# Two attention blocks on one chip: TensorE waits for each bank's last reader alone, and every engine's steps stand in a new written-out order

### What does this kernel compute?

```python
xn = layernorm(x)                               # (16, 512, 128)
x + causal_attention(xn) + local_transformer(xn)
# causal_attention: 16 heads of 64, logits (q k^T + bias) / 64, softmax, @ Wo + bo

def layer(x, ...):                              # twice; 8 heads of 64
    h = shift_token(x)                          # half of the channels from the row before
    q, k, v = split(h @ wqkv, 3)
    q, k = rotary_xpos(l2norm(q) * qs, l2norm(k) * ksc)
    x = x + local_attention(q, k, v) @ wo       # windows of 64, with the window before
    h = layernorm(shift_token(x)) * lg + lb
    a, g = split(h @ w1 + b1, 2)
    return x + (a * gelu(g)) @ w2 + b2
```

### What was edited?

The waits of TensorE in the local transformer: for each bank of PSUM the program now keeps which semaphore its last reader raises and to what count, and a step waits for that one alone (`bank_read`, `bank_written`) in place of all readers of the bank. Waits that others imply (`hT_lo` in a projection, `v_out` in `weigh_values`) are gone. Those left are put in another order, so that another semaphore than before comes last and rides on the matmul.

The order: the slot loops of all five engines are written out as lists in a new order, with the same steps and the same arithmetic. More local steps are placed in the last head pairs of the causal part, among them, on TensorE, `input_T(3)`, `project_k(2)` and `k_T(1)`. Of the 20 filler matmuls of the end, 8 stand after `mlp_T(7)` and 12 after `second(7)`; before, the two groups stood around `mlp_T(7)`. The diff shows TensorE's part, and one turn of its list and of VectorE's.

```diff
@@ -765,32 +769,34 @@
 
             def local(b, p, place):
 
-                here = (p, place) if b == B else None
-                if here == (0, 1):
+                here = (b, p, place)
+                if here == (2, 0, 0):
                     input_T(0)
-                elif here == (0, 2):
+                elif here == (2, 0, 2):
                     project_q(0)
-                elif here == (0, 5):
+                elif here == (2, 0, 5):
                     project_k(0)
-                elif here == (1, 0):
+                elif here == (2, 1, 0):
                     input_T(1)
-                elif here == (1, 2):
+                elif here == (2, 1, 1):
+                    q_T(0)
                     project_v(0)
-                elif here == (1, 3):
-                    q_T(0)
+                elif here == (2, 1, 3):
                     project_q(1)
-                elif here == (1, 5):
+                elif here == (2, 1, 4):
                     project_k(1)
-                elif here == (1, 7):
+                elif here == (2, 1, 7):
                     k_T(0)
-                elif here == (2, 4):
+                elif here == (2, 2, 4):
                     input_T(2)
                     scores(0)
                     project_q(2)
-                elif here == (3, 4):
+                elif here == (2, 3, 4):
                     project_v(1)
-                elif here == (3, 8):
+                    input_T(3)
+                    project_k(2)
                     q_T(1)
+                    k_T(1)
 
             def keep_busy(n):
 
@@ -1749,61 +2185,59 @@
     ps_q, ps_k, ps_v, ps_mlp, ps_s, ps_t, ps_o = bank[0], bank[1], bank[1], bank[6], bank[4:6], bank[2:4], bank[7]
     hT_hi, hT_lo, qkr, qT, kT, v, vm, L, PT, OT = (w.get(n) for n in ("hT_hi", "hT_lo", "qkr", "qT", "kT", "v", "vm", "L", "PT", "OT"))
     mask, ident_r, wo4 = w["mask"], w["ident_r"], w["wo4"]
-    written = w["written"]
+    written, read_by = w["written"], w["read_by"]
 
     def project(g, k, ps):
 
         l, r = g // NT, g % 2
-        if g % NT == 0:
+        if g % NT == 0 and k == 0:
             pe.wait_ge(att[f"w_lo{l}"], 2)
-        pe.wait_ge(att["hT_lo"], g + 1)
         w_hi, w_lo = w["w_hi"][l], w["w_lo"][l]
         nc.tensor.matmul(ps[:], hT_hi[:, r, :], w_hi[k], start=True, stop=False)
         nc.tensor.matmul(ps[:], hT_lo[:, r, :], w_hi[k], start=False, stop=False)
         return nc.tensor.matmul(ps[:], hT_hi[:, r, :], w_lo[k], start=False, stop=True)
 
-    def first_bank_read():
-
-        pe.wait_ge(att["hT_lo"], written["hT"])
-        pe.wait_ge(att["q_squared"], written["q"])
-        pe.wait_ge(att["q_products"], written["q"])
-
-    def second_bank_read():
-
-        pe.wait_ge(att["k_squared"], written["k"])
-        pe.wait_ge(att["k_products"], written["k"])
-        pe.wait_ge(att["v_out"], written["v"])
+    def bank_read(n):
+
+        reader, count = read_by.get(n, (None, 0))
+        if count > 0:
+            pe.wait_ge(att[reader], count)
+
+    def bank_written(n, reader):
+
+        written[reader] = written.get(reader, 0) + 1
+        read_by[n] = (reader, written[reader])
 
     @steps
     def input_T(g):
 
         if g == 0:
             pe.wait_ge(w["causal"]["logits"], 8 * HP * B)
+        bank_read(0)
         pe.wait_ge(att[f"hs{g % TT}"], shifted_count(g % TT) * (g // TT + 1))
-        first_bank_read()
         nc.tensor.transpose(ps_q[:, 0:P], hs[:, g % TT, :], ident[:]).then_inc(att["hT_done"], 1)
-        written["hT"] += 1
+        bank_written(0, "hT_lo")
 
     @steps
     def project_q(g):
 
-        first_bank_read()
+        bank_read(0)
         project(g, 0, ps_q).then_inc(att["q_done"], 1)
-        written["q"] += 1
+        bank_written(0, "q_products")
 
     @steps
     def project_k(g):
 
-        second_bank_read()
+        bank_read(1)
         project(g, 1, ps_k).then_inc(att["k_done"], 1)
-        written["k"] += 1
+        bank_written(1, "k_products")
 
     @steps
     def project_v(g):
 
-        second_bank_read()
+        bank_read(1)
         project(g, 2, ps_v).then_inc(att["v_done"], 1)
-        written["v"] += 1
+        bank_written(1, "v_out")
 
     def rotated_T(g, k):
         for n in range(FC):
@@ -1814,19 +2248,17 @@
     def q_T(g):
 
         pe.wait_ge(att["q_rotated"], 2 * (g + 1))
-        pe.wait_ge(att["qT_out"], written["qT"])
-        pe.wait_ge(att["PT_out0"], written["probs_T_even"])
+        bank_read(2)
         rotated_T(g, 0).then_inc(att["qT_done"], 1)
-        written["qT"] += 1
+        bank_written(2, "qT_out")
 
     @steps
     def k_T(g):
 
         pe.wait_ge(att["kr"], g + 1)
-        pe.wait_ge(att["kT_out"], written["kT"])
-        pe.wait_ge(att["PT_out1"], written["probs_T_odd"])
+        bank_read(3)
         rotated_T(g, 1).then_inc(att["kT_done"], 1)
-        written["kT"] += 1
+        bank_written(3, "kT_out")
 
     @steps
     def scores(g):
@@ -1842,8 +2274,8 @@
             nc.tensor.matmul(ps_s[a][:].rearrange("p (k j) -> p k j", k=FC), same,
                              mask[row, min(t, 1), :].unsqueeze(1).to_broadcast([row.stop - row.start, FC, P]),
                              start=True, stop=False, skip_group_check=True)
+        pe.wait_ge(att["kT_out"], g + 1)
         pe.wait_ge(att["qT_out"], g + 1)
-        pe.wait_ge(att["kT_out"], g + 1)
         if g == 0:
             pe.wait_ge(w["s_fill"], 1)
         pe.sem_inc(w["gate_pe"], 1)
@@ -1865,19 +2297,17 @@
     def probs_T_even(g):
 
         pe.wait_ge(att["probs_even"], g + 1)
-        pe.wait_ge(att["qT_out"], written["qT"])
-        pe.wait_ge(att["PT_out0"], written["probs_T_even"])
+        bank_read(2)
         probs_T(g, 0)
-        written["probs_T_even"] += 1
+        bank_written(2, "PT_out0")
 
     @steps
     def probs_T_odd(g):
 
         pe.wait_ge(att["probs_odd"], g + 1)
-        pe.wait_ge(att["kT_out"], written["kT"])
-        pe.wait_ge(att["PT_out1"], written["probs_T_odd"])
+        bank_read(3)
         probs_T(g, 1)
-        written["probs_T_odd"] += 1
+        bank_written(3, "PT_out1")
 
     @steps
     def weigh_values(g):
@@ -1885,12 +2315,10 @@
         t = g % TT
         if g == 0:
             pe.wait_ge(w["s_fill"], 3)
-        pe.wait_ge(att["v_out"], g + 1)
-        pe.wait_ge(att[f"vm{t}"], (32 if t > 0 else 16) * (g // TT + 1))
-        pe.wait_ge(att["OT_out"], written["weighed"])
-        pe.wait_ge(att["x_out"], written["wo"])
+        bank_read(7)
         for a in range(2):
             pe.wait_ge(att[f"PT_out{a}"], g + 1)
+        pe.wait_ge(att[f"vm{t}"], (32 if t > 0 else 16) * (g // TT + 1))
         for k in range(FC):
             for half in range(2):
                 for a in range(2):
@@ -1900,17 +2328,16 @@
                                             PT[:, a, k, q], start=True, stop=True)
                     if k == FC - 1 and half == 1:
                         last.then_inc(att[("pv_even", "pv_odd")[a]], 1)
-        written["weighed"] += 1
+        bank_written(7, "OT_out")
 
     @steps
     def project_out(g):
 
-        pe.wait_ge(att["OT_out"], written["weighed"])
-        pe.wait_ge(att["x_out"], written["wo"])
+        bank_read(7)
         for k in range(FC):
             last = nc.tensor.matmul(ps_o[:, 0:D], OT[:, k, :], wo4[:, g // NT, k, :], start=(k == 0), stop=(k == FC - 1))
         last.then_inc(att["wo_done"], 1)
-        written["wo"] += 1
+        bank_written(7, "x_out")
 
     @steps
     def mlp_T(p):
@@ -1929,14 +2356,13 @@
         l, r = p // PAIRS, p % 2
         w1_hi, w1_lo, hT_hi, hT_lo = w["w1_hi"], w["w1_lo"], w["mT_hi"][:, r, :], w["mT_lo"][:, r, :]
         if j == 0:
-            pe.wait_ge(mlp["w_lo"], l + 1)
+            if p % PAIRS == 0:
+                pe.wait_ge(mlp["w_lo"], l + 1)
             pe.wait_ge(mlp["hT_lo"], p + 1)
         elif hidden_bank(p, j) == hidden_bank(p, j - 1):
             pe.wait_ge(mlp["H"], 3 * p + j)
-        elif j == 1:
-            first_bank_read()
         else:
-            second_bank_read()
+            bank_read(hidden_bank(p, j))
         ps_j = bank[hidden_bank(p, j)]
         for part, ps in ((1, ps_j[0:CH[j], 0:2 * P]), (0, ps_j[0:CH[j], 2 * P:4 * P])):
             col = slice(part * HID + j * P, part * HID + j * P + CH[j])
@@ -1971,45 +2397,215 @@
                                         w["w2"][0:rows, p // PAIRS, j, :], start=(j == 0), stop=(j == 2))
         last.then_inc(mlp["y_done"], 1)
 
+    @steps
     def keep_busy(n):
 
-        for _ in range(n):
+        for _ in range((8, 12)[n]):
             nc.tensor.matmul(ps_s[1][:, 0:P], ident[:], ident[:], start=True, stop=True)
 
     def run():
-        for s in range(SLOTS):
-            project_out(tile(s - 3, 1))
-            k_T(tile(s - 2, 1))
-            project_q(tile(s - 1, 1))
-            hidden(pair(s - 4), 1)
-            scores(tile(s - 2, 1))
-            probs_T_even(tile(s - 2, 0))
-            probs_T_odd(tile(s - 2, 0))
```

(440 more changed lines are left out.)

393 lines of the change are left out of this document (359 added, 34 removed).

### Where does the old version spend its time?

The page is one execution under the profiler, slowest core; times in us unless marked ns, Lnnn a source line. Parts: engine busy times, 40 slices in busy tenths (PEclk is TensorE's granted clock), DMA queues, the critical chain, the costliest instruction groups (busy, mean ns, idle before and its releaser), DMA issues.

```text
span 369.5 us, 9726 instructions; the slowest of 8 cores (365.2 to 369.5 us)
## 1 busy us (share of the span) xinstructions
PE 342.6 (93%) x3198; PEld 268.2 (73%) x3198; DVE 267.1 (72%) x700; ACT 287.6 (78%) x812; POOL 237.7 (64%) x311
## 2 busy tenths in 40 slices
PE   8979999999999999988988889999999999988795
PEld 8757677777777777656766667887778778776695
DVE  3565786666666666668798899888889988885242
ACT  2398878888888888875478789898989999897541
POOL 1389765483464534558899887788797778682201
PEclk9998999999999999999999999999999999999699
DMA  3896400000000160010013020030203002120100
GB/s 69 195 229 146 123 1 2 3 0 2 3 0 3 45 160 4 4 57 12 11 27 72 15 46 7 16 66 18 59 16 68 20 9 52 26 64 17 28 16 14
DMA packets 24476, 15.93 MB, mean 43 GB/s; under 512 B 13087, under 2 KB 21611, under 8 KB 24427
## 3 DMA queue, kind: packets, MB, share of 16 engines
q1 hardware_dynamic: 24251, 15.25, 17.6%
q10 hardware_dynamic: 176, 0.07, 0.1%
HBM read 9.13 MB, written 0.55 MB: 26 GB/s over the span
## 4 chain that ended last, share of the span: by engine, by line
PE 69%; DVE 9%; ACT 8%; issue 6%; DMA 4%; POOL 2%; SPq 1%; DVEq 0%; ACTq 0%; POOLq 0%
PE banks L877 10%; PE banks L855 9%; PE banks L833 8%; PE banks L1854 4%; PE banks L1899 4%; PE banks L1970 3%; PE banks L1861 3%; PE banks L901 3%; PE banks L738 3%; PE banks L739 3%; PE banks L740 3%; ACT f_L L1422 2%; DMA f_causal_L<-in_L_attn_Wv 2%; PE banks L1911 2%; PE banks L1842 2%
## 5 line engine op out<-in xcount | busy, mean ns | idle before, releaser
L388 POOL TENSOR_SCALAR f_causal_L<-f_causal_L,rinv 128x128 f32<-128x128 f32 (+3 forms) x128 | 65.3, 532 | 56.1 <-DVE rinv L684 56.0
L494 ACT ACTIVATE f_causal_L<-f_causal_L,nmax 128x256 f32<-128x256 f32 (+3 forms) x128 | 71.2, 559 | 18.5 <-DVE nmax L666 18.4
L666 DVE CUSTOM_DVE_ANT_0 f_causal_L<-banks,f_rows 128x256 f32<-128x256 f32 (+3 forms) x128 | 58.3, 480 | 21.1 <-PE banks L833 21.0
L1422 ACT ACTIVATE f_L<-banks,f_nmax,f_rn 128x128 f32<-128x128 f32 x128 | 57.0, 468 | 3.2 <-DVE f_nmax L1615 3.2
L1253 POOL TENSOR_TENSOR f_causal_L<-f_rows 128x256 f32<-128x256 f32 x64 | 53.3, 859 | 5.0 <-DVE f_rows L1537 4.6
L1273 POOL TENSOR_TENSOR f_rn<-f_ssq,f_mhalf 128x16 f32<-128x16 f32 x16 | 46.7, 2916 | 10.1 <-DVE f_ssq L1589 9.5
L855 PE MATMUL banks<-ident,f_causal_L 128*128 128x128 f32 x320 | 46.7, 278 | 1.5 <-DVE causal_PT L254 1.2
L855 PEld LDWEIGHTS banks<-ident,f_causal_L 128*128 128x128 f32 x320 | 37.2, 142 | 12.5 <-issue 5.8
L877 PE MATMUL banks<-causal_PT,v 128*64 128x512 f32 (+3 forms) x256 | 38.0, 439 | 0.4 <-DVE f_acc L717 0.4
L877 PEld LDWEIGHTS banks<-causal_PT,v 128*64 128x64 f32 x256 | 15.8, 136 | 20.5 <-issue 19.8
L254 ACT ACTIVATE causal_PT<-banks 128x512 f32<-128x512 f32 x48 | 28.3, 589 | 0.4 <-PE banks L855 0.3
(11 more groups left out here) (187 smaller groups left out, 941.6 us busy)
## 6 DMA issues: line engine op xcount, KB each, us to landing
f_causal_L<-f_causal_L SPq DMA_DIRECT2D x28, 128.0 KB, 2.3
f_rows<-bias_rows SPq DMA_DIRECT2D x3, 512.0 KB, 11.5
f_w_raw<-in_L_ffn_wqkv SPq DMA_DIRECT2D x1, 768.0 KB, 4.5
f_rows<-in_L_ffn_wqkv SPq DMA_DIRECT2D x1, 768.0 KB, 6.6
f_w<-in_L_ffn_w SPq DMA_DIRECT2D x2, 341.0 KB
f_acc<-in_L_attn_x SPq DMA_DIRECT2D x2, 256.0 KB, 7.7
f_rows<-bias_rows SPq DMA_DIRECT2D x2, 256.0 KB, 8.6
f_causal_L<-in_L_attn_Wv SPq DMA_DIRECT2D x2, 256.0 KB, 9.4
```

Source lines behind the costliest of these rows:

```text
L388: nc.gpsimd.tensor_scalar(t, t, rinv[:, h % RING, a, i:i + 1], 1.0, ALU.mult, ALU.mult).then_inc(s_N, 1)
L494: nc.scalar.activation(t, t, ACT.Exp, bias=nmax[:, ep % RING, a, i:i + 1], scale=-1.0, accum_out=rsum[:, ep % RING, a, i:i + 1]).then_inc( ...
L666: nc.vector.tensor_tensor_reduce(out=L[:, p % RING, a, LOFF[i]:LOFF[i] + (i + 1) * P], in0=ps_s[a][i], in1=bias_tab[:, 2 * p + a, T - (i + ...
L1422: nc.scalar.activation(L[:, r, a, k, :], ps_s[a][:, k * P:k * P + P], ACT.Exp, bias=nmax[:, r, a, k:k + 1], scale=rn[:, r, 2 * k + a:2 * k ...
```

### What were the times without the change?

| | |
|---|---|
| time, median of 3 runs | 369.94 us (369.63 to 372.02) |
| profiled execution, slowest core | span 369.5 us (cores 365.2 to 369.5) |
| TensorE matmuls busy | 342.6 us, 93% |
| TensorE weight loads | 268.2 us, 73% (they overlap matmuls) |
| ScalarE | 287.6 us, 78% |
| VectorE | 267.1 us, 72% |
| GpSimd | 237.7 us, 64% |
| mean granted TensorE clock, slowest core | 0.986 |

### What was predicted before the run?

TensorE was taken to bound the local part, with no matmul removed. Gains of 3.5 us in the turns, 1 at the passage and 1.5 at the end, less 0.5, made 5.5 us: 364.5 us, range 358 to 371.

### What happened to the run time?

Slower: a run takes 1.2% more time than it did.

The changed kernel takes 375.36 us (median of 4 runs, 374.36 to 376.72) against 370.51 us: the ratio is 1.0125, with a 95% interval of 1.0088 to 1.0161. It is slower by 1.25%, 4.85 us between the medians, where a gain of 5.5 us was forecast.

A forecast was written before the change was run, and what follows sets the result against it.

The forecast's parts named there:

- half a microsecond won in each turn: Local turns: covering TensorE's gaps of 0.37 and 0.18 us wins some 0.5 us a turn, 3.5 us over about seven.
- The way to a slower kernel: Local turns: a late operand in a fixed list stalls TensorE 0.8 us a turn, giving 375.5 us; slower had chance 0.13.
- Fewer waits: Local turns: fewer waits should cover 0.18 us before the values are weighed, perhaps as much again at the scores.
- The passage: Causal to local part, 185 to 200 us: local work pulled ahead fills about 1 us of TensorE's 2.2 us idle.
- The end: Drained end, 340 to 350 us at a granted clock of 0.77: a denser list wins about 1.5 us.
- The loss of up to 1 us from moving the fillers: End: twelve filler matmuls now stand behind everything; if the clock drops again, 1 us is lost.

### Why was the prediction wrong?

**The main cause.** The new lists put VectorE's products of two SBUF operands beside GpSimd's work on large operands, and such instructions hold each other up: VectorE's 128x512 product takes 1.52 to 1.57 us beside a like one on GpSimd and 0.69 us alone. In five turns of the local part VectorE is busy for 100.6 us instead of 95.3 with as many instructions, its results come late, and TensorE, which follows a fixed list, waits: the turns take 110.9 us instead of 105.5 (medians over the cores). With GpSimd's rotation and scaling replaced by powers over 2 or 4 elements, which take nearly as long (0.70 against 0.73 us and 1.00 against 1.04), the gap between the new order and the old one, both with the new waits (for each bank's last reader alone), fell from 5.1 to 1.2 us in the turns, and the two kernels took 368.6 and 368.9 us, where they had taken 375.4 and 369.1.

**The step that failed: half a microsecond won in each turn.** The forecast's largest term was 3.5 us, 0.5 us in each of about seven turns. I read TensorE's small gaps in a turn of 21.05 us (0.37 us before the second MLP product, 0.18 us before the values are weighed), and took it that whatever covers them is won. The first gap was covered in four of the five turns; in one a wait of 0.8 us stands there. But VectorE and ScalarE were busy for 19.0 and 19.4 of those 21.05 us, which I left out of the sum: an order that moves their steps has about 2 us of slack to move them in, and their durations are not constants. Instead of 0.5 us won, a turn lost 1.1 us on average, and three of the five 1.2 to 2.6 us.

**The way to a slower kernel was named and given too little weight.** The prediction named a fixed list in which TensorE stalls once a turn for VectorE or ScalarE, and priced it at 375.5 us; 375.4 us was measured. It was given 13%. That the numbers meet is in part luck: the price was 0.8 us in each of seven turns with nothing won, and measured were 1.1 us in each of five, with 1.7 us won back at the end. Its mechanism was half right: the step did not merely stand in the wrong place, it also took longer, 1.57 us for a product that took at most 1.23 us in the kernel before.

**Fewer waits.** They were to cover 0.18 us a turn, twice. The gap did vanish, but with the new waits in the old order a turn still took 21.1 us, with 2.0 us of waits for VectorE's gated block in five turns as before: the time saved at one wait was spent elsewhere. What sets the length of that turn is not shown; it is not VectorE's load alone, since 4.1 us less of it left the five turns as long. In the new order the new waits did win about 1.3 us in the five turns (112.2 to 110.9 us). In the old order they won 1.4 to 2.3 us in all (369.1 us against 370.5, and against 371.2 with a ratio of 0.9937 beside it), outside the turns: in the slowest core's span above all, where the lowest mean clock of a core is 0.991 instead of 0.986.

**The passage** from the causal to the local part. One microsecond was expected from filling it. From 185 to 200 us TensorE is busy 0.9 us longer, but the first transposes of the MLP start at 217.9 us against 218.3, within the spread of the cores. More work pulled ahead moved nothing that can be measured.

**The end.** Here the forecast held in size: 1.5 us were to be won by the denser list, and the stretch up to the last `mlp_T` takes 30.9 us instead of 32.45. The loss of up to 1 us from moving the fillers was seen as well, on some cores: on the slowest one 16 passes of them took 3.43 us at a granted clock of 0.52, where 24 took 2.84 us in the kernel before, and two of the eight cores needed 11.5 us instead of 10.4 for the last stretch. With the fillers put back alone the kernel took 374.9 us, which is not told apart from 375.4.

**The range.** 358 to 371 us missed the time by 4 us. Its upper bound was drawn from the gains failing, not from a turn that gets longer, though a loss of 0.8 us a turn had just been priced.

### What carries over to other kernels?

When three engines are each busy for over 90% of a turn, the gaps of the fullest one are no measure of what a new order can win: add up every engine's slack in the turn, and ask of each pair of steps on VectorE and GpSimd that comes to overlap whether VectorE multiplies two SBUF operands while GpSimd works on large ones. Compare busy times at equal instruction counts, stretch by stretch; a sum that grew points to contention, and the groups that grew say where. Then look whether a full engine waits for the stretched step: in the old order 4.1 us of VectorE's time in five turns went away and won nothing. And test lists of several engines only as a set: one engine's list put back alone took 18 to 22 us more than the kernel before.

### What did the runs show of the hardware?

- **VectorE and GpSimd hold each other up over SBUF.** A 128x512 product of two SBUF operands on VectorE took 0.69 to 0.70 us free, and 1.55 and 1.57 us when it started 0.04 and 0.02 us behind a like one on GpSimd. That is about the 1.04 us of GpSimd's instruction plus 0.5 us. In the other direction, GpSimd's rotation over 128x256 took 0.71 to 0.75 us beside VectorE's products from PSUM, and 1.17 us (median, up to 1.22) beside VectorE's products of two SBUF operands. The Trainium skill, "SBUF — State Buffer", section "SBUF: two separate sides", says that VectorE, in an instruction with two SBUF inputs against a GpSimd instruction that reads SBUF, and GpSimd share a pair of ports of which whoever comes first holds it for its whole instruction. With large operands the trace nearly agrees: VectorE ends 0.55 us after GpSimd does, a little less than the 0.69 us of a product that starts then. With a power over 4 elements on GpSimd it does not: GpSimd's instruction lasted 1.00 us and read SBUF, and VectorE's beside it took 0.70 us. The measurement decides: the length of GpSimd's instruction alone does not say how long VectorE is held.
- **A PSUM operand kept VectorE's instructions at their length.** The rotary products, of one operand in PSUM and one in SBUF, took 1214 ns before and 1215 ns after, and none of them in the five turns of the eight cores took less than 1.19 or more than 1.23 us, whatever GpSimd did beside it.
- **A reduction from SBUF kept its length too.** `f_ssum`, over 128x512 with one SBUF operand, took 0.65 to 0.69 us throughout both kernels, also beside GpSimd's rotations and products.
- **A turn does not follow one engine's gaps.** With the waits cut in the old order, the turn stayed at 21.1 us, with TensorE idle for 0.69 us in it.
